# A rebuilt Q, K and V phase of an attention kernel: ACT takes the first and third bf16 part of Q and K, DVE the second

**Trace summary.** The page is one execution under the profiler, slowest core; times in us unless marked ns, Lnnn a source line. Parts: engine busy times, 40 slices in busy tenths (PEclk is TensorE's granted clock), DMA queues, the critical chain, the costliest instruction groups (busy, mean ns, idle before and its releaser), DMA issues.

```text
span 7457.1 us, 120843 instructions
## 1 busy us (share of the span) xinstructions
PE 6932.6 (93%) x46976; PEld 2420.1 (32%) x46976; DVE 6473.1 (87%) x11991; ACT 4727.9 (63%) x5823; POOL 415.1 (6%) x256
## 2 busy tenths in 40 slices
PE   6999889999799988999979998899998999889998
PEld 3222352222322246222332224622233222452222
DVE  8999659997899965999789995599978999559996
ACT  2777534777377753577737775357773777535776
POOL 3000011000200001000020000200002000020000
PEclk7999998999799999899979999989997999998999
DMA  5000011000400001100040000210004000021000
GB/s 152 18 18 1 1 51 52 18 18 13 125 18 18 1 1 64 39 18 18 12 125 18 18 1 1 70 33 18 18 15 123 18 18 1 1 79 24 18 18 24
DMA packets 182801, 242.72 MB, mean 33 GB/s; under 512 B 15168, under 2 KB 160448, under 8 KB 182208
## 3 DMA queue, kind: packets, MB, share of 16 engines
q1 hardware_dynamic: 182208, 234.78, 11.4%
HBM read 124.62 MB, written 109.05 MB: 31 GB/s over the span
## 4 chain that ended last, share of the span: by engine, by line
DVE 78%; PE 14%; issue 4%; ACT 3%; DMA 1%; SPq 0%; DVEq 0%; PEldq 0%; ACTq 0%
DVE pmax L807 67%; PE ps L1064 3%; PE ps L1296 3%; ACT work L526 2%; PE ps L1130 2%; PE ps L1161 1%; DVE st_words L761 1%; PE ps L1235 1%; PE ps L1150 1%; PE ps L1057 1%; PE ps L1089 1%; DVE work L731 1%; DVE x_res L870 1%; DVE st_words L945 1%; PE ps L1115 1%
## 5 line engine op out<-in xcount | busy, mean ns | idle before, releaser
L807 DVE TENSOR_REDUCE pmax<-ps 128x1 f32<-128x512 f32 x8192 | 5083.6, 683 | 66.3 <-PE ps L1150 22.4
L526 ACT ACTIVATE work<-ps 128x1024 f32<-128x1024 f32 x4096 | 3995.3, 1021 | 1624.9 <-PE ps L1130 1612.8
L1130 PE MATMUL ps<-work,k 64*128 64x512 bf16 (+1 forms) x16384 | 3198.1, 380 | 5.8
L1150 PE MATMUL ps<-k,work 64*128 64x512 bf16 x8192 | 2994.8, 401 | 153.4 <-DVE pmax L807 80.8
L1161 PE MATMUL ps<-work 128*32 128x512 f32 x16384 | 2181.9, 605 | 4.8 <-ACT work L526 4.8
L1130 PEld LDWEIGHTS ps<-work,k 64*128 64x128 bf16 (+1 forms) x16384 | 964.3, 94 | 2093.8 <-ACT work L526 1583.1
L1150 PEld LDWEIGHTS ps<-k,work 64*128 64x128 bf16 x8192 | 768.7, 94 | 1557.0 <-DVE pmax L807 1257.3
L1161 PEld LDWEIGHTS ps<-work 128*32 128x32 f32 x16384 | 322.4, 108 | 509.7 <-issue 496.9
L825 DVE RECIPROCAL rden<-ps 128x16 f32<-128x16 f32 x128 | 32.3, 253 | 420.8 <-PE ps L1216 419.7
L424 POOL TENSOR_TENSOR ksb<-ksb,work 128x512 f32<-128x512 f32 x56 | 68.3, 1220 | 3083.4 <-ACT work L495 3083.4
L457 POOL TENSOR_SCALAR work<-work 128x512 f32<-128x512 f32 x32 | 65.5, 2047 | 3010.6 <-ACT work L628 3010.0
(11 more groups left out here) (140 smaller groups left out, 3971.5 us busy)
## 6 DMA issues: line engine op xcount, KB each, us to landing
k_lead<-work SPq DMA_DIRECT2D x128, 256.0 KB, 2.5
q_lead<-work SPq DMA_DIRECT2D x128, 256.0 KB, 2.5
k<-k_lead SPq DMA_DIRECT2D x48, 512.0 KB, 6.8
work<-q_lead SPq DMA_DIRECT2D x48, 512.0 KB, 11.6
k_rest<-work SPq DMA_DIRECT2D x64, 256.0 KB, 2.9
q_rest<-work SPq DMA_DIRECT2D x64, 256.0 KB, 2.8
k<-k_rest SPq DMA_DIRECT2D x48, 256.0 KB, 8.1
work<-q_rest SPq DMA_DIRECT2D x48, 256.0 KB, 12.7
```

Of the source, the lines that this page charges most:

```text
L526: act.activation(prob[:, g % 2, 2 * half:2 * half + 2, :], ps[:, E_BANK + 2 * half:E_BANK + 2 * half + 2, :], ACT.Exp)\
L807: ve.tensor_reduce(pmax[:, at:at + 1], ps[:, bank, :], AX.X, ALU.max).then_inc(max_free, 1)
L1130: return pe.matmul(ps[:, E_BANK + 2 * (h % LOW) + h // LOW, :], k6[rows, at_k:at_k + P], q6[rows, at_q:at_q + CH], start=not rest, stop=bo ...
L1150: pe.matmul(ps[:, bank, :], q6[lead_rows(h), at_q:at_q + P], k6[lead_rows(h), at_k:at_k + CH], start=True, stop=True).then_inc(max_ready, 1)
```

**Timings so far.**

| what | value |
|---|---|
| median of 3 runs | 7458.67 us (7457.58 to 7459.49) |
| the profiled execution's own time | 7458.94 us |
| its span in the profile | 7457.1 us |
| PE busy | 6932.6 us (93%) |
| DVE busy | 6473.1 us (87%) |
| ACT busy | 4727.9 us (63%) |
| POOL busy | 415.1 us (6%) |
| chain that ended last | DVE 78%, PE 14%, issue 4%, ACT 3%, DMA 1% |
| of it, maxima of the ring (L807) | 67% |

**Computes.**

```python
def ffn(x, Wq, bq, Wk, bk, Wv, bv, Wp, bp, Wr, br, Ws, bs, temperature, query_embedding):
    def heads(W, b):
        return (x @ W.T + b).reshape(Bsz, Nn, H, hd).transpose(0, 2, 1, 3)
    q, k, v = heads(Wq, bq), heads(Wk, bk), heads(Wv, bv)
    q_norm = q / norm(q, axis=-1, keepdims=True)
    q_scaled = (q_norm + query_embedding[None]) * softplus(temperature)[None]
    attn = softmax(einsum('bhqd,bhkd->bhqk', q_scaled, k) / sqrt(hd), axis=-1)
    h = einsum('bhqk,bhkd->bhqd', attn, v)
    ...
x = x + 0.5 * ffn(layernorm(x))
x = x + recurrent(layernorm(x))
x = x + 0.5 * ffn(layernorm(x))
```

**Change tried.** The bf16 cutting moves to PSUM. K's and Q's biases and Q's embedding are added by PE, with matmuls of ones against rows that hold the three bf16 parts of the bias. ACT copies the first part out of PSUM as bf16, PE subtracts it in PSUM by a matmul with the negated identity, DVE copies the second part out, PE subtracts it, and ACT copies the third. GpSimd no longer cuts K. V is made chunk by chunk instead of at the end. Lead rows and rest rows are stored and loaded separately; the ring visits its score tiles with the key chunk as the outermost loop, and its first 48 tiles wait only for the first three chunks of K and the first of Q. PSUM banks are dealt out anew, the normalised x of the second attention layer lies in another region, and the bias rows are made once at the start. Semaphores that counted over the whole run are cleared in each pass.

```diff
...
-E_BANK, O_BANK, M_BANK = 0, 4, 5
+O_BANK, M_BANK, E_BANK = 0, 1, 4
+XV_BANK, Q_BANK, K_BANK, QT_BANK = 0, 2, 4, 6
...
-        qt, kc = divmod(r, C)
+        kc, r = divmod(p, TPC * LOW)
+        h, qt = divmod(r, TPC)
         return h + (0 if low else LOW), qt, kc
...
+        load_rows(k6, k_lead, LEADING, 0, 0, c * CH, (c + 1) * CH, first_in if c < C - 1 else k_last_in)
...
     for c in range(C):
         if c >= 1:
...
+            store_k_rest(c - 1)
+            load_k_lead(c - 1)
+            store_q_lead(c - 1)
+            load_k_rest(c - 1)
+            store_q_rest(c - 1)
...
+            load_q_lead(0, 1, first_in)
+            load_q_rest(0, 1, rest_in)
+        store_k_lead(c)
+    store_k_rest(C - 1)
+    load_k_lead(C - 1)
+    store_q_lead(C - 1)
+    store_q_rest(C - 1)
+    load_k_rest(C - 1)
+    load_q_lead(1, C, q_more_in)
+    load_q_rest(1, C, q_more_in)
+    for x in "kq":
...
-            gp.wait_ge(k_read, s * KIN * C + KIN * c + a + 1)
-            pool.did(gp.tensor_tensor(kf[:, a, :], kf[:, a, :], kst[:, a, 0, :], ALU.subtract))
-            pool.wait(gp, b)
-            waited(gp)
-            pool.did(gp.tensor_copy(kst[:, a, 1, :], kf[:, a, :]))
-            pool.wait(gp, b)
-            gp.tensor_tensor(kst[:, a, 2, :], kf[:, a, :], kst[:, a, 1, :], ALU.subtract)\
-              .then_inc(k_parts, 1)
-    gp.wait_ge(xt_ps, (s + 1) * KIN * C)
...
+    def part(x, c, i):
+        bank, stage, slot = (K_BANK, kst, K_SLOT[i]) if x == "k" else (QT_BANK, qst, Q_SLOT[i])
         for a in range(KIN):
...
+            if i == 0:
+                act.wait_ge(k_ps if x == "k" else qt_ps, 2 * c + a + 1)
+                if c >= 1:
+                    act.wait_ge(lead_stored[x][a], LEAD_OUT * c)
+                    act.wait_ge(rest_stored[x][a], REST_OUT * c)
+            else:
+                act.wait_ge(left[x][i - 1], 2 * c + a + 1)
+            act.activation(stage[:, a, slot, :], ps[:, bank + a, :], ACT.Identity).then_inc(part_out[x][i], 1)
+    def xt_copy(c):
+        for kt in range(KIN):
+            act.wait_ge(xt_ps, 2 * c + kt + 1)
+            act.copy(xn_t[:, kt, c * CH:(c + 1) * CH], ps[:, XV_BANK + kt, :]).then_inc(xt_sb, 1)
+    xt_copy(0)
+    for c in range(C):
+        if c >= 1:
+            part("q", c - 1, 0)
+            part("k", c - 1, 2)
+        for a in range(2):
+            act.wait_ge(q_ps, 2 * c + a + 1)
             if c >= 1:
...
+                act.wait_ge(q_ss, c)
+            act.activation(qsq[:, a, :], ps[:, Q_BANK + a, :], ACT.Square).then_inc(q_sq, 1)
+        act.wait_ge(q_ss, c + 1)
+        guess(b, rnorm[:, 1, :], rnorm[:, 0, :]).then_inc(q_rn, 1)
+        if c == 0:
+            act.wait_ge(xn_ready, (s + 1) * C)
+        for i in range(2):
+            act.wait_ge(v_ps, 2 * c + i + 1)
+            act.copy(v_all[:, c * TPC + 2 * i:c * TPC + 2 * i + 2, :, 0:HD],
+                     ps[:, XV_BANK + i, :].rearrange("p (t h d) -> p t h d", t=2, h=H)).then_inc(v_copied, 1)
+        part("k", c, 0)
+        if c >= 1:
+            part("q", c - 1, 2)
...
+            xt_copy(c + 1)
+    part("q", C - 1, 0)
+    part("k", C - 1, 2)
+    part("q", C - 1, 2)
     def exp_unit(g):
...
+    def part(x, c, i):
+        bank, stage, slot = (K_BANK, kst, K_SLOT[i]) if x == "k" else (QT_BANK, qst, Q_SLOT[i])
+        for a in range(KIN):
+            ve.wait_ge(left[x][i - 1], 2 * c + a + 1)
+            ve.tensor_copy(stage[:, a, slot, :], ps[:, bank + a, :]).then_inc(part_out[x][i], 1)
     for c in range(C):
...
+            ve.wait_ge(q_sq, 2 * c + a + 1)
             last = ve.tensor_reduce(rnorm[:, 0, a * 2 * H:(a + 1) * 2 * H].rearrange("p (t h) -> p t h", t=2),
                                     heads(qsq[:, a, :], 2), AX.X, ALU.add)
         last.then_inc(q_ss, 1)
         if c >= 1:
...
+            part("q", c - 1, 1)
...
         for a in range(2):
...
+            if c >= 1:
+                ve.wait_ge(qt_ps, 2 * c)
             scale = rnorm[:, 1, a * 2 * H:(a + 1) * 2 * H].rearrange("p (t h) -> p t h", t=2).unsqueeze(3)\
                 .broadcast_to([P, 2, H, HD])
...
+            ve.tensor_tensor(heads(qn[:, a, :], 2), heads(ps[:, Q_BANK + a, :], 2), scale, ALU.mult)\
               .then_inc(q_done, 1)
...
+        part("k", c, 1)
+    part("q", C - 1, 1)
...
+    ve.tensor_scalar(bias_rows[:, i, :], words[0], ident[:, 0:1], None, ALU.mult).then_inc(bias_step, 1)
+    ve.wait_ge(bias_step, n + 5)
+    for r, part in ((1, words[1]), (2, third)):
+        ve.scalar_tensor_tensor(bias_rows[:, i, :], part, ident[:, r:r + 1], bias_rows[:, i, :],
+                                ALU.mult, ALU.add).then_inc(bias_step, 1)
...
     for j in range(2):
         t = c * TPC + 2 * a + j
         for kt in range(KIN):
             last = pe.matmul(ps[:, bank, j * D:(j + 1) * D], acts[:, kt, t * P:(t + 1) * P], w[:, kt, :],
...
+                             start=kt == 0, stop=bias is None and kt == KIN - 1)
...
         pe.wait_ge(out_read, (b + 1) * 2 * C)
...
+        pe.wait_ge(xt_sb, 2 * (c + 1))
+        if c >= 1:
+            pe.wait_ge(q_done, 2 * c)
         for a in range(2):
...
+            natural(c, a, wq, xn_t, Q_BANK + a, q_ps, bq_rows)
+    def keys(c):
+        if c >= 1:
+            pe.wait_ge(part_out["k"][2], 2 * c)
+        for a in range(KIN):
+            for kt in range(KIN):
+                pe.matmul(ps[:, K_BANK + a, :], wk[:, kt, a * P:(a + 1) * P], xn_t[:, kt, c * CH:(c + 1) * CH],
+                          start=kt == 0, stop=False)
+            pe.matmul(ps[:, K_BANK + a, :], bk_rows[:, a * P:(a + 1) * P], ones[:, :], start=False, stop=True)\
+              .then_inc(k_ps, 1)
+    def values(c):
+        for i in range(2):
+            natural(c, i, wv, xn_t, XV_BANK + i, v_ps)
+    def turned_queries(c):
+        pe.wait_ge(q_done, 2 * (c + 1))
+        if c >= 1:
+            pe.wait_ge(part_out["q"][2], 2 * c)
...
+            pe.matmul(ps[:, QT_BANK + kt, :], emb_rows[:, kt * P:(kt + 1) * P], ones[:, :],
+                      start=True, stop=False)
             for j in range(TPC):
                 a, t = divmod(j, 2)
...
+                last = pe.matmul(ps[:, QT_BANK + kt, j * P:(j + 1) * P],
+                                 qn[:, a, t * D + kt * P:t * D + (kt + 1) * P], ident[:, :],
+                                 start=False, stop=j == TPC - 1, is_transpose=True)
             last.then_inc(qt_ps, 1)
...
+    def leave(x, c, i):
+        bank, stage, slot = (K_BANK, kst, K_SLOT[i]) if x == "k" else (QT_BANK, qst, Q_SLOT[i])
+        pe.wait_ge(part_out[x][i], 2 * (c + 1))
+        for a in range(KIN):
+            pe.matmul(ps[:, bank + a, :], neg_ident[:, :], stage[:, a, slot, :],
+                      start=False, stop=True, skip_group_check=True)\
+              .then_inc(left[x][i], 1)
+    for c in range(C):
+        queries(c)
+        if c >= 1:
+            leave("q", c - 1, 0)
+        values(c)
+        if c >= 1:
+            leave("q", c - 1, 1)
+        keys(c)
+        if c + 1 < C:
+            pe.wait_ge(v_copied, 2 * (c + 1))
+            transposes(c + 1, normed, xn_ready, s * C + c + 2, xt_ps)
+        leave("k", c, 0)
+        turned_queries(c)
+        leave("k", c, 1)
+    leave("q", C - 1, 0)
+    leave("q", C - 1, 1)
     def column(ch, h, rest, t):
...
         last.then_inc(pv_done, 1)
...
+    pe.wait_ge(v_copied, 2 * C)
+    pe.wait_ge(first_in, PAIR_IN * C)
     for e in range(RING_PRO):
+        if e == NT // C * (C - 1):
+            pe.wait_ge(k_last_in, PAIR_IN)
         if e == NT:
...
+            pe.wait_ge(q_more_in, 2 * PAIR_IN)
             pe.wait_ge(ops_loaded, GROUP_IN)
         element(e)
...
```

More of the change, by code:

```diff
@@ L48 @@
 VE = HD + 1
-E_BANK, O_BANK, M_BANK = 0, 4, 5
+O_BANK, M_BANK, E_BANK = 0, 1, 4
+XV_BANK, Q_BANK, K_BANK, QT_BANK = 0, 2, 4, 6
 M_BANKS = 3
 LN_SET, LN_EXP_SET = 5, 6
-Q_SLOT = (1, 2, 0)
-K_SLOT = (0, 1, 2)
+K_SLOT, Q_SLOT = (0, 1, 2), (1, 2, 0)
+TRIPLE = 3
 class Steps:
@@ L81, in build @@
     RING_PRO = NT + 4 * LEAD + 1
-    HEADS_IN = 16 * 4
-    GROUP_IN = 2 * HEADS_IN
-    STORED = 16 * 3
+    PAIR_IN = 16 * 2
+    GROUP_IN = 4 * PAIR_IN
+    LEAD_OUT, REST_OUT = 16 * 2, 16
     counts = {}
@@ L131, in build @@
         wmlp = sb("wmlp", [P, HT, D])
-        bq, bv, bp = (sb(n, [P, D]) for n in ("bq", "bv", "bp"))
-        embs = sb("embs", [P, D])
+        bv, bp = (sb(n, [P, D]) for n in ("bv", "bp"))
+        neg_ident = sb("neg_ident", [P, P], BF16)
+        ones = sb("ones", [P, CH], BF16)
+        bias_rows = sb("bias_rows", [P, 3, D], BF16)
+        bq_rows, bk_rows, emb_rows = (bias_rows[:, i, :] for i in range(3))
         brs = sb("brs", [P, NGATE + NSH])
-        bk = sb("bk", [P, KIN])
         temp = sb("temp", [P, 4, H])
@@ L228, in build @@
         q_ps, k_ps, v_ps, qt_ps = sem("q_ps"), sem("k_ps"), sem("v_ps"), sem("qt_ps")
[L229 to L232, removed]
+        v_copied, v_ready, q_ss = sem("v_copied"), sem("v_ready"), sem("q_ss")
```

(156 more changed lines are left out.)

89 lines of the change are left out of this document (22 added, 67 removed).

**Effect.** The edit hardly moved the run time (-0.48%).

The kernel with the change takes 7422.98 us (7418.18 to 7428.73), against 7458.67 us before: a ratio of 0.9952 with an interval of 0.9939 to 0.9966, or 35.7 us less. The forecast was 7385 us, 74 us less.

A forecast was written before the change was run, and what follows sets the result against it. The prediction took PE to become the limit of the phase before the ring, in place of DVE. It summed 7459 - 80 (shorter phases) + 8 (bias rows) to near 7385 us, range 7335 to 7440 us.

The forecast's parts named there:

- DVE bounds the phase, and PE will after the change: Stretch before the ring in each pass: DVE, busiest at 61.7 of 78.2 us, falls to some 30; PE becomes the limit.
- ACT rises to about 38 us: ACT's busy time in the stretch before the ring: 64 outputs of some 0.6 us, 0.68 us with a bias.
- The phase takes 67 to 73 us: Stretch before the ring: 52 us of PE work, 11 to 17 us of added bf16 matmuls, 4 us at head and tail.
- That is about 10 us less than now: Gain in the stretch before the ring, now 78 to 84 us: about 10 us a pass, 80 us over eight.
- The DRAM wait goes behind the first 48 tiles: PE's 10.97 us idle before the ring, while the last of K returns from DRAM, moves behind the ring's first 48 tiles.
- The ring stays as it is: The ring after the phase, 1024 maxima a pass on DVE, was claimed to be unchanged.
- The bias rows cost some 8 us once: At the start of the kernel, making the bias rows adds some 8 us, once.
- Slower if PE waits a microsecond at most handoffs: Rival: PE waits at subtraction handoffs before the ring, phase about 86 us, time about 7500 us; chance of slower 0.08.

**Why the forecast had the right direction and half the size.**

The forecast was 7385 us, from a phase shorter by 10 us in each of eight passes and some 8 us of new work at the start; 7423 us was measured. The main cause of the shortfall is a term that the sum did not have. The change clears 34 more semaphores on PE at the end of each attention pass, between the last product with V and the first transpose, where PE is what everything waits for. The gap there grew from 1.2 to 5.26 us, 32.3 us in eight passes. With these clears moved into the middle of the pass, behind a wait for GpSimd's addition that had long ended, the kernel took 7387.7 us.

- **DVE bounds the phase, and PE will after the change.** Right. DVE fell from 61.7 to 26.8 us in a phase (about 30 forecast), PE rose to 64.0 us of 69.2. The forecast put DVE's fall down to the operations that it loses. That is not all of it. Some 21 us of the 61.7 (an estimate: each instruction's time less what the same shape takes undisturbed) were instructions drawn out beside GpSimd's work, which is gone from the phase as well.
- **ACT rises to about 38 us.** Wrong, without effect. It stayed at 30.8 us against 31.3. It has 62 instructions in a phase as before: it lost the f32 copies of Q and K and got as many bf16 parts.
- **The phase takes 67 to 73 us.** Right: 68.0 to 70.0 us in all passes. The added bf16 matmuls, worth 56 of 512 columns, were estimated at 0.2 to 0.3 us each. In the trace the next matmul starts 0.22 us after one of 512 columns (the median) and 0.11 us after one of 256, some 12 us in a phase. Their rows give 0.38 us for one, as a row overlaps the next.
- **That is about 10 us less than now.** Too small. The phase before takes 82.1 us on average, 78.7 to 84.3, and now 69.0, so 13.0 us and 104.4 us over eight. This step was mis-sized by 24 us, in the direction that would have made the kernel faster than forecast. The forecast's own ranges, 78 to 84 and 67 to 73 us, lie 11 us apart. In the first layer's passes 10.3 us were gained, as forecast, and in the second layer's 15.8 us. There the old phase ended with a cast of DVE that took 8.91 us instead of 0.43 us beside GpSimd's addition to x, and the first maximum waited 5.5 to 5.8 us for it. The change moved that addition into the ring, a gain for which the sum had no term; no run has it alone.
- **The DRAM wait goes behind the first 48 tiles.** Right, but it is the smaller part. With the first tile waiting for all four chunks of K again, a phase grew by 3.8 us, so 9.2 of the 13.0 us have another source. In the old phase (the one at 1891 us) DVE cut the last part of K late, behind all of its query work, with two operations of 2.7 and 2.6 us beside GpSimd where the same shape takes 0.7 us undisturbed. The store of K's last lead rows was issued 71.5 us after the first Q matmul, and in the new phase, where DVE makes the second part with one copy, 63.7 us after it.
- **The ring stays as it is.** This step failed. It is the same 1024 maxima at the same pace, but its start moved by 13 us against GpSimd's addition of 8.8 us. In the first layer a cast of 8 columns on DVE then took 5.2 us on average beside it instead of 1.9 us. In sum the ring grew by 14.5 us, all but 0.7 of it in the first attention layer's passes. With that addition held back behind the cast the kernel took 7404.4 us. The Trainium skill, "Advanced Engine Details and Errata", section "GPSIMD Details", says that GpSimd shares a read and a write interface with DVE and conflicts with DVE instructions that have two SBUF inputs or run in a two-port mode. The trace agrees in what is let through and what is not: beside the addition the reduce from PSUM takes 0.69 us and a reduce from SBUF to SBUF 0.22 us as ever, and the cast from SBUF to SBUF is held until the addition's end.
- **The bias rows cost some 8 us once.** Near: the first Q matmul starts 9.2 us later, with DVE's work on these rows ahead of it.
- **Slower if PE waits a microsecond at most handoffs.** It did not happen: the 32 subtractions of a phase cost PE 3.9 us of idle time in all, as other matmuls lie between a part's copy and its subtraction.

In sum, the semaphore clears at the seam and the ring's collision, 46.8 us together, were put at nothing, and the phase's gain was put 24 us too low, which hid half of that. By the trace: -104.4 for the phase, +32.3 for the clears, +14.5 for the casts, +9.2 at the start, and +8.4 behind the gaps, which is -40.0 us. So 64 of the 104 us were given back. The medians of the timed executions give -35.7 us. With the clears spread and the addition held back the kernel took 7370.7 us, 89 us below the kernel before and near the 95 us that the shorter phase less the work at the start comes to. The stretches from the first transpose to the next phase, 1146.0 us in sum before, take 1154.4 to 1157.1 us in the three traces that have the clears at the end of the pass and 1151.5 and 1153.1 us in the two that have them spread. So the clears explain some 3 us of the +8.4; what makes the rest was not tried.

**What to carry to other kernels.**

When a change adds semaphores that are cleared in each pass, ask where the clears stand: a clear is no busy time in a profile, but on the engine that everything waits for each one costs about 0.12 us, and they belong into a stretch where that engine has slack. A diff's bookkeeping at the seam between two stages deserves a line in the sum like its arithmetic. When a stage starts earlier, list what the idle engines do at fixed times, on a DMA's arrival for example, and ask what they will now collide with. And when a busy time of DVE enters a forecast, look whether its instructions are longer than the same shape is elsewhere: here a third of it was time drawn out beside GpSimd, and went with GpSimd's work.

**What the runs showed of the hardware that was not expected.**

- A semaphore clear on PE costs about 0.12 us: 34 more of them lengthen the gap by 4.0 us. No other engine's clears were measured.
- DVE's cast of 8 columns from SBUF to SBUF, about 0.18 us by itself, is not slowed in proportion but held until GpSimd's tensor addition ends, 1.8 to 5.5 us long in the eight meetings of the two kernels in the first layer (four passes each), always ending with the addition to within 0.1 us. A cast of 512 columns, 0.43 us by itself, took 8.91 us beside the same addition in the four second-layer phases of the kernel before, and ended 0.3 us after it.
- TensorE's clock was at its lower level for a while behind the gap of 5.3 us: the granted clock is 0.70 to 0.81 over the next 10 us in the eight passes. Behind the gap of 1.2 us it is 1.00 in all eight passes of the kernel before, and with the clears spread 1.00 in four and 0.83 in four. The cost on the path was small: the stretches behind the gaps are longer by 0.4 to 1.1 us in seven passes and by 2.5 us in one, the clock's part in it not measured alone.
- In the rebuilt phase at 1889 us, with PE busy for 64.0 us of 69.2, the granted clock is 0.96 of 2.4 GHz; in the same pass before, with PE busy for 52.2 us of 78.2, it was 0.85.
